# A macaron block's kernel: FFN weight scales from the maxima of their factors, eighteen idle matmuls at the head, the third group's n1 rows turned by VectorE, and new orders on every engine

## The edit

The scale of W1 and of W2 no longer comes from the product's largest entry but from a bound on it, made of the factors' largest entries and the length of the sum; VectorE takes these maxima from the loaded factors. Each half of W2 is scaled and split straight from PSUM, with its sign folded into the scale. The loads come in another order (the first two tiles of x ahead of all weights, Wa behind x's groups 2 and 4). The head has 18 idle matmuls in place of 8. The n1 rows of the third group (group 2) leave `DIRECT`. The orders of TensorE, ScalarE, VectorE and GpSimd are written anew from the head to the tail; of these only TensorE's beginning and end and VectorE's beginning are shown.

```diff
-    DIRECT = {1: (0, 1, 2), 2: (0,), 3: (LAST - 1, LAST)}
+    DIRECT = {1: (0, 1), 2: (0,), 3: (LAST - 1, LAST)}
-    WARM_UP = 8
+    WARM_UP = 18
...
-    ORDER = [("busy", WARM_UP), ("w1", 0), ("w1", 1), ("w2", 0, 0), ("w2", 0, 1), ("peak1", 0), ("w2", 0, 2),
-             ("rows0", 0), ("rows0", 1), ("scale1", 0), ("w2", 0, 3), ("w2", 1, 0), ("w2", 1, 1), ("w2", 1, 2),
-             ("w2", 1, 3), ("tile0", 0), ("peak2", 0), ("tile0", 1), ("scale2", 0), ("leaves1", 0, 0),
-             ("leaves1", 0, 1), ("ffn1", 0, 0), ("peaks", 0), ("ffn1", 0, 1), ("scales", 0), ("rows1", 1, 0),
+    ORDER = [("busy", WARM_UP), ("w1", 0), ("rows0", 0), ("rows0", 1), ("peak1", 0), ("w1", 1), ("scale1", 0),
+             ("w2", 0, 0), ("w2", 0, 1), ("w2", 0, 2), ("peak2", 0), ("w2", 0, 3), ("tile0", 0), ("tile0", 1),
+             ("scale2", 0), ("w2", 1, 0), ("w2", 1, 1), ("w2", 1, 2), ("w2", 1, 3), ("leaves1", 0, 0),
+             ("leaves1", 0, 1), ("ffn1", 0, 0), ("ffn1", 0, 1), ("peaks", 0), ("rows1", 1, 0), ("rows1", 1, 1),
...
-             ("leaves3", 3, 0), ("leaves3", 3, 1), ("logits3", 4, 0), ("ffn3", 3, 0), ("ffn3", 3, 1), ("ffn3", 3, 2),
-             ("leaves3", 4, 0), ("leaves3", 4, 1), ("ffn3", 3, 3), ("ffn3", 4, 0), ("ffn3", 4, 1)]
+             ("ffn3", 2, 1), ("logits3", 4, 0), ("ffn3", 2, 2), ("leaves3", 3, 0), ("leaves3", 3, 1), ("ffn3", 2, 3),
+             ("leaves3", 4, 0), ("leaves3", 4, 1), ("ffn3", 3, 0), ("ffn3", 3, 1), ("ffn3", 3, 2), ("ffn3", 3, 3),
+             ("ffn3", 4, 0), ("ffn3", 4, 1)]
...
+            load(0)
             load_routers()
             load_wq(0)
-            load(0)
             load_wq(1)
+            load_wout(0)
             load_leaves()
-            load_wout(0)
             load_wout(1)
             load(1)
             load_wx()
-            load_wa()
             load(2)
             load(4)
+            load_wa()
             load(3)
+            move_squares(1, 2)
...
             def w1_hi():
+                act.wait_ge(w1_product, 1)
                 weights_hi(W1_READY, [(w1h[:, :, 0:NODES], psum[:, W1_BANKS, 0:NODES], W_1)])
-            def sign_w2():
-                act.wait_ge(w2_product, 2)
-                act.wait_ge(sign_read, 2)
-
-                nc.scalar.activation(w2_s[:, 1, :], psum[:, W2_BANKS[1], :], ACT.Copy, scale=sign[:, :])\
-                  .then_inc(w2_signed, 1)
-
-            def w2_hi():
-                act.wait_ge(w2_signed, 1)
-                weights_hi(W2_READY, [(w2h[:, :, :], w2_s, W_2)])
+            def w2_hi(j):
+                act.wait_ge(w2_scaled, KL)
+                act.wait_ge(w2_product, j + 1)
+                nc.scalar.activation(w2h[:, j, :], psum[:, W2_BANKS[j], :], ACT.Copy, scale=w2_scales[:, j:j + 1])\
+                  .then_inc(w2_hi_made, 1)
...
+            def bound(ready, cols, halves, other):
+
+                first = halves[0]
+                row_peaks(ready, factor_row[:, first:first + 3], 3)
+                link(nc.vector.scalar_tensor_tensor(peak_row[:, cols], factor_row[:, first:first + 1],
+                                                    factor_row[:, first + 1:first + 2],
+                                                    factor_row[:, other:other + 1], ALU.max, ALU.mult))
...
-            def w1_peak():
-                dve.wait_ge(w1_product, 1)
-                nc.vector.reduce_max(peak[:, W1_COL], psum[:, W1_BANKS, 0:NODES], AX.XY,
-                                     apply_absolute_value=True).then_inc(peaked, 1)
+            def factor_peak(col, w, semaphore):
+                nc.vector.reduce_max(factors[:, col:col + 1], w, AX.XY, apply_absolute_value=True)\
+                  .then_inc(semaphore, 1)
...
+            def w2_lo(j):
+                dve.wait_ge(w2_hi_made, j + 1)
+                nc.vector.scalar_tensor_tensor(w2l[:, j, :], psum[:, W2_BANKS[j], :], w2_scales[:, j:j + 1],
+                                               w2h[:, j, :], ALU.mult, ALU.subtract).then_inc(w2_lo_made, 1)
...
-            w1_peak()
+            b_peak()
+            routers_peak()
+            wq_peak(0)
             decay_bias()
-            w1_scale()
+            wq_peak(1)
+            wout_peak(0)
             first_rows_lo(0)
             first_rows_lo(1)
-            row_stats(1, 1, 0)
+            w1_scale()
+            leaves_peak()
+            wout_peak(1)
+            for t in range(3):
+                row_stats(1, 1, t)
             w1_lo()
...
+            for t in range(3):
+                transpose_squares(1, 2, t)
+            gate_weights_lo(1)
+            transpose_squares(1, 2, 3)
```

More of the change, by code:

```diff
@@ L420, in _ @@
             row_scales(1, 2)
-            normalise_row(1, 2, 0)
+            for t in range(4):
+                normalise_row(1, 2, t)
             for t in range(4):
                 columns_lo(2, 0, t)
+            for t in range(4):
+                columns_lo(1, 2, t)
             row_scales(1, 3)
-            for t in range(1, 4):
-                normalise_row(1, 2, t)
             row_scales(2, 1)
             row_shift(2, 1)
-            for t in range(4):
+            for t in range(3):
                 normalise_row(1, 3, t)
-            for t in range(4):
+            columns_lo(2, 1, 0)
+            normalise_row(1, 3, 3)
+            for t in range(1, 4):
                 columns_lo(2, 1, t)
             row_scales(2, 2)
-            columns_lo(1, 3, 0)
-            columns_lo(1, 3, 1)
             row_shift(2, 2)
-            columns_lo(1, 3, 2)
-            columns_lo(1, 3, 3)
+            for t in range(4):
+                columns_lo(1, 3, t)
+            row_scales(3, 0)
+            row_shift(3, 0)
             row_scales(1, 4)
-            row_scales(3, 0)
+            for t in range(3):
+                columns_lo(3, 0, t)
             normalise_row(1, 4, 0)
             normalise_row(1, 4, 1)
-            row_shift(3, 0)
             for t in range(4):
                 columns_lo(2, 2, t)
-            for t in range(4):
-                columns_lo(3, 0, t)
             row_scales(2, 3)
+            columns_lo(3, 0, 3)
             row_shift(2, 3)
@@ L452, in _ @@
             row_scales(3, 1)
-            columns_lo(2, 3, 0)
             row_shift(3, 1)
-            for t in range(1, 4):
+            for t in range(4):
                 columns_lo(2, 3, t)
-            columns_lo(3, 1, 0)
-            columns_lo(3, 1, 1)
             row_scales(2, 4)
-            columns_lo(3, 1, 2)
-            columns_lo(3, 1, 3)
             row_shift(2, 4)
+            for t in range(4):
+                columns_lo(3, 1, t)
             row_scales(3, 2)
@@ L647, in _ @@
             w1_hi()
-            sign_w2()
+            wx_peak()
             tanh_1(0, 0)
-            w2_hi()
+            w2_hi(0)
+            w2_hi(1)
             leaves1_hi(0, 0)
             leaves1_hi(0, 1)
-            wx_peak()
             wa_peak()
-            gate_weights_hi(0)
             for t in range(4):
                 rows_hi(1, 1, t)
+            gate_weights_hi(0)
+            gate_weights_hi(1)
             norm_row(2, 0, 0)
             norm_row(2, 0, 1)
-            gate_weights_hi(1)
-            for t in range(4):
-                rows_hi(2, 0, t)
             tanh_1(1, 0)
+            rows_hi(2, 0, 0)
+            rows_hi(2, 0, 1)
             tanh_1(1, 1)
+            rows_hi(2, 0, 2)
+            rows_hi(2, 0, 3)
             gate_weights_hi(2)
@@ L667, in _ @@
             r_gate(0, 0)
-            r_decay(0, 0)
+            i_gate(0, 0)
+            i_gate(0, 1)
             leaves1_hi(1, 0)
@@ L671, in _ @@
             r_gate(0, 1)
-            i_gate(0, 0)
-            i_gate(0, 1)
-            r_square(0, 0)
             for t in range(4):
-                rows_hi(1, 2, t)
+                columns_hi(1, 2, t)
+            tanh_1(2, 0)
+            r_decay(0, 0)
             r_decay(0, 1)
-            r_gate(0, 2)
             for t in range(4):
                 norm_row(2, 1, t)
-            r_decay(0, 2)
-            tanh_1(2, 0)
             tanh_1(2, 1)
+            r_gate(0, 2)
             r_gate(0, 3)
-            i_gate(0, 2)
             leaves1_hi(2, 0)
             leaves1_hi(2, 1)
+            r_decay(0, 2)
+            r_decay(0, 3)
+            i_gate(0, 2)
             i_gate(0, 3)
-            r_square(0, 1)
-            r_square(0, 2)
-            r_decay(0, 3)
+            for t in range(3):
+                r_square(0, t)
+            for t in range(4):
+                columns_hi(2, 1, t)
             r_square(0, 3)
-            columns_hi(2, 1, 0)
-            columns_hi(2, 1, 1)
             for t in range(4):
                 r_rest(0, t)
-            columns_hi(2, 1, 2)
-            columns_hi(2, 1, 3)
             roots(0)
@@ L701, in _ @@
             r_gate(1, 1)
+            columns_hi(1, 3, 0)
+            columns_hi(1, 3, 1)
+            i_gate(1, 0)
+            columns_hi(1, 3, 2)
             r_decay(1, 0)
```

(437 more changed lines are left out.)

142 lines of the change are left out of this document (60 added, 82 removed), and 35 rows, old and new, of the table ORDER.

## The program it belongs to

```python
x = x + 0.5 * ffn(layernorm(x))
x = x + recurrence(layernorm(x))
x = x + 0.5 * ffn(layernorm(x))            # the same weights as the first

def ffn(x):
    gate = sigmoid((x @ Wq.T) @ routers.T)             # 255 nodes
    leaf_prob = product of gate or 1 - gate down a tree of depth 8    # 256 leaves
    return (leaf_prob @ leaf_values) @ Wout_w.T + Wout_b

def recurrence(x):
    r, i = sigmoid(x @ Wa.T + ba), sigmoid(x @ Wx.T + bx)
    at = sigmoid(Lam) * exp(-r * log(8))
    y[t] = at[t] * y[t - 1] + sqrt(1 - at[t] ** 2) * (i * x)[t]       # along the 2048 tokens
```

## Where the time went without the edit

| | before |
|---|---|
| runs | 244.41, 245.12 and 264.41 us, median 245.12 |
| profiled execution | 244.89 us, span 243.1 us on the slowest core |
| spans of the 8 cores | 238.8 to 243.1 us |
| TensorE busy (matmuls) | 221.1 us, 91% of the span |
| VectorE busy | 188.8 us, 78% |
| ScalarE busy | 168.2 us, 69% |
| GpSimd busy | 89.0 us, 37% |
| read from and written to HBM | 9.44 and 4.19 MB |

### Its profile

One profiled execution on the slowest core, in us unless ns is written; L12 is line 12 of the kernel. 1 busy time (PEld: TensorE's weight loads), 2 busy tenths in 40 slices (PEclk: granted clock), 3 DMA queues, 4 the chain that ended last, 5 costly groups with the idle time before them and its releaser, 6 DMA issues. The chain is left out here.

```text
span 243.1 us, 3918 instructions; the slowest of 8 cores (238.8 to 243.1 us)
## 1 busy us (share of the span) xinstructions
PE 221.1 (91%) x1334; PEld 140.1 (58%) x1334; DVE 188.8 (78%) x477; ACT 168.2 (69%) x275; POOL 89.0 (37%) x127
## 2 busy tenths in 40 slices
PE   5399947999999999999999999999998989896993
PEld 5386432579488444665446574446847678475740
DVE  3024979899898987379769997998498999983683
ACT  2501237498457895797896989979998899865510
POOL 1061006483825073940850214407404084072400
PEclk9999995799999999999999999999999999999999
DMA  5999970000001643007303042150034620040036
GB/s 113 214 306 330 323 269 3 0 0 3 1 0 19 157 69 108 0 3 177 81 0 88 4 88 85 21 154 0 0 89 74 186 87 3 0 162 13 0 118 230
DMA packets 10821, 21.75 MB, mean 89 GB/s; under 512 B 1073, under 2 KB 2609, under 8 KB 10546
## 3 DMA queue, kind: packets, MB, share of 16 engines
q1 hardware_dynamic: 10656, 21.50, 32.2%
q10 hardware_dynamic: 146, 0.01, 0.0%
HBM read 9.44 MB, written 4.19 MB: 56 GB/s over the span
## 5 line engine op out<-in xcount | busy, mean ns | idle before, releaser
L886 DVE BATCH_NORM_STATS2 stats<-resid 128x6 f32<-128x512 f32 x48 | 31.1, 682 | 4.6 <-DMA resid<-in_x 4.3
L567 ACT ACTIVATE norm<-resid,shift,rstd 128x512 f32<-128x512 f32 x32 | 27.7, 933 | 6.0 <-POOL shift L376 5.8
L403 POOL TENSOR_TENSOR n2l<-cols,n2h 128x512 f16<-128x512 f32 (+1 forms) x20 | 19.8, 1015 | 30.2 <-ACT n2h L575 29.4
L1429 PE MATMUL psum<-n2h,wxh 128*128 128x512 f16 (+1 forms) x80 | 25.8, 336 | 0.0
L1429 PE MATMUL psum<-n2h,wxl 128*128 128x512 f16 (+1 forms) x80 | 25.8, 336 | 0.0
L1429 PE MATMUL psum<-n2h,wal 128*128 128x512 f16 (+1 forms) x80 | 25.4, 336 | 0.0
L1429 PE MATMUL psum<-n2h,wah 128*128 128x512 f16 (+1 forms) x80 | 25.4, 336 | 0.0
L366 POOL TENSOR_SCALAR var_eps<-moments 128x4 f32<-128x4 f32 (+1 forms) x15 | 3.0, 198 | 57.0 <-DVE moments L891 56.8
L403 POOL TENSOR_TENSOR n3l<-norm,n3h 128x512 f16<-128x512 f32 (+1 forms) x12 | 12.5, 1066 | 20.8 <-ACT n3h L575 20.8
L1435 PE MATMUL psum<-n2l,wxh 128*128 128x512 f16 (+1 forms) x80 | 19.0, 337 | 0.0
L1435 PE MATMUL psum<-n2l,wah 128*128 128x512 f16 (+1 forms) x80 | 18.8, 336 | 0.0
(11 more groups left out here) (149 smaller groups left out, 566.4 us busy)
## 6 DMA issues: line engine op xcount, KB each, us to landing
out_x<-resid SPq DMA_DIRECT2D x7, 512.0 KB, 3.4
resid<-in_x SPq DMA_DIRECT2D x3, 1024.0 KB, 19.8
cols<-squares_b SPq DMA_DIRECT2D x12, 256.0 KB, 4.4
norm<-squares SPq DMA_DIRECT2D x12, 256.0 KB, 4.4
norm<-in_w_q SPq DMA_DIRECT2D x2, 512.0 KB, 10.6
resid<-in_x SPq DMA_DIRECT2D x2, 512.0 KB, 16.2
norm<-in_w_out SPq DMA_DIRECT2D x2, 512.0 KB, 11.3
state<-in_w_x SPq DMA_DIRECT2D x1, 1024.0 KB, 17.1
```

What stands on the lines that cost most here:

```text
L403: nc.gpsimd.tensor_tensor(split_view(nl[n][:, k, :], g), by_token(columns_of(n, g), g, k), split_view(nh[n][:, k, :], g), ALU.subtract).th ...
L567: nc.scalar.activation(to, of, ACT.Identity, bias=shift[n][:, at:at + 1], scale=rstd[n][:, at:at + 1]).then_inc(normed[n], 1)
L886: nc.vector.bn_stats(stats[n][:, at, :], resid[:, at, :]).then_inc(stat[n], 1)
L1429: nc.tensor.matmul(o, *pairs_[q], start=(q == 0), stop=False)
```

## Expected

The prediction took TensorE to bound the kernel between head and tail. Head about 5 us, transposes 1.9 and tail 0.5 made 7.4 us, less 1 us for new waits, giving 238.7 us, range 234.5 to 243.0.

## Measured

The kernel now needs 4.9% more time.

The changed kernel takes 257.2 us (median of four runs, 256.18 to 257.96), the kernel before 246.0 us in the four runs beside it, one of them at 264.41 us; the ratio is 1.049, with a 95% interval of 1.036 to 1.062. It is slower, and the time lies far outside the predicted range.

What follows compares the result with a forecast made beforehand.

Steps and rivals of the forecast that it cites:

- TensorE bounds the kernel between head and tail: Between head and tail: TensorE sets the time, 48.4 of 50 us busy in one late stretch.
- W1's first passes were slow because the engine had waited, though the record said 1.00; longer idle work would save 1.5 us: Head: W1's first passes read as slow after a 3.73 us wait; longer idle work saves about 1.5 us.
- The load order costs about 1.5 us: Head: loading x in front of Wq takes back about what the longer idle work saves, about 1.5 us.
- Head about 5 us: Head: W2's second half fills the tree wait, first FFN matmul some 3 us sooner; no clock fall, 2 us more.
- The wait at the tree: Head: TensorE's 2.94 us wait for the tree, to be filled by W2's second half, about 5 us of work.
- the clock of 0.70 from 40 to 50 us: Head: granted clock should no longer fall to 0.70 over 40 to 50 us, saving 2 us more.
- Transposes 1.9 us: In a full TensorE stretch: sixteen transposes leave TensorE for VectorE and a DMA, saving 1.9 us.
- tail 0.5 us: Tail: more FFN tiles behind the last logits may fill part of a 1.97 us wait, saving 0.5 us.
- 1 us off for new waits: Whole kernel: 1 us taken off the gain, as ScalarE is busy 46.8 of 50 us late and all orders are new.
- The other side: the gain runs out in the middle, 244 us: Middle: VectorE and ScalarE set the pace, head's gain gone by the tail, 244 us; no separate chance given.

Runs made afterwards that it cites:

- the pause: Changed kernel with its 18 idle matmuls, W1's first product also waiting for the leaf values, against the kernel before: 242.91 us, ratio 0.990.

## Looking back

### Why the prediction was wrong

The main cause of the outcome is the ten further idle matmuls, whose results nobody reads, at the head of TensorE's work. They keep TensorE at its full rate up to W1 (the product of Wq and the routers), so that dense fp32 products of real data begin at the full clock on all eight cores. Then the chip takes one or more pairs of cores from a granted 1.00 to 0.81, for about 160 us of a span that is 231 to 234 us without it. The changed kernel with the old count of 8 idle matmuls took 237.25 us (0.965 of before, 0.959 to 0.972) where the change took 257.2; the kernel before with 18 took 264.38 us. In the profiled execution of the changed kernel the pair that fell needed 253.8 and 254.8 us and the other six cores 230.9 to 233.8.

The runs point to the full clock at the start of real products as the link, and not to the idle matmuls as such. With idle matmuls of zeros the kernel still took 258.24 us. With the 18 kept and W1 held back by 3.2 to 7.1 us, so that its first passes ran at a granted 0.50, it took 242.91, and one of its nine executions had low pairs. With W1's operands replaced by zeros, which leaves W1 out, the fall moved from 14.5 to 23.8 us, behind the products of W2 (leaf values and Wout). That the count of idle matmuls decides is shown; that it works by the full clock at the start is argued from these three runs. The held-back W1 also came later and further apart on the cores, and with 8 idle matmuls one core of eight did begin W1 at the full rate (3.68 us for its first half) and kept its clock.

The Trainium skill, "TensorE: Matmul & The Clock Gate", section "Seeing it yourself", tells of a peak-current limiter that sets 13/16 of the clock once three cores of a die run dense matmuls, and that doesn't trip on zeros. By that rule 0.81 is this limiter, and its dependence on data agrees with W1 of zeros leaving 14 to 15 us at 1.00. The page has a whole die fall and stay low as long as the load lasts. Here pairs of cores fell, one pair of a die and not the other, and the clock came back under full load at 174.7 us; with 8 idle matmuls all eight cores ran this work in four executions and none was low. In these points the measurement decides.

Point by point:

- *TensorE bounds the kernel between head and tail.* Right, and it is what made the low clock so dear: from 100 to 174 us the low core did 351 passes without a gap, another core 412.
- *W1's first passes were slow because the engine had waited, though the record said 1.00; longer idle work would save 1.5 us.* The reading was right: with 8 idle matmuls core 3's record shows 0.50 there, and W1's first half takes 5.15 us in place of 3.61. Right as a local saving, too: the first matmul of the recurrence's gates came at 48.2 us in the mean of the change's six undisturbed cores, and at 49.6 us in the mean of the cores with 8 idle matmuls. **This is the step that failed as a term of the sum**: it was booked as 1.5 us gained and nothing lost, and what came with it was some 20 us on the cores that set the time.
- *The load order costs about 1.5 us.* Mis-sized, as far as W1's start shows it: W1 began at 9.72 us in the mean of the cores before (8.40 to 11.45), at 10.06 us after (9.12 to 11.20), and at 10.44 us with the new order and 8 idle matmuls. That is 0.3 to 0.7 us later.
- *Head about 5 us.* Right where the clock stayed: the first gate matmul came at 53.6 us in the mean of the cores before and at 48.2 us in that of the six undisturbed cores after, 5.4 us sooner. The wait at the tree went from 2.94 to 0.51 us (core 4), and the clock of 0.70 from 40 to 50 us is gone there.
- *Transposes 1.9 us, tail 0.5 us, 1 us off for new waits.* Too small in sum: from the first gate matmul to the end the cores took 187.9 us before (core 0) and 184.3 us after (core 0), 3.6 us less in place of 1.4. Sixteen transposes fewer gave 2.1 us of TensorE (8.3 to 6.2 us on core 4), near the forecast. The wait for the last normalised rows went from 1.97 to some 0.7 us, 1.3 us in place of 0.5. The 1 us of new waits doesn't show.
- *The other side: the gain runs out in the middle, 244 us.* The wrong rival. The engines kept pace wherever the clock stayed at 1.00. A rival on the clock was to be had: one of the three runs of the kernel before stood at 264.41 us, and the changed term acted on the clock.

Without the ten further idle matmuls and their 1.5 us the forecast would have been 240.2 us, a gain of 4.9 us; measured was 237.25 us, 8.8 us less than the undisturbed executions of the kernel before beside it (median 246.02). So the other mechanisms held, and in sum they gave nearly twice what they were booked at. That 238.7 us lies close to 237.25 is luck.

What stays open is why the low clock is rare when W1 begins at 0.50 (none of four executions with 8 idle matmuls, one of nine with the pause), although W2's real products follow at 1.00 in those too. Either the step in load from nothing to full-rate real work counts, or that the cores take it in time with one another; with a cold start both are softened. No run separates them. Nor is it known what brings the low clock to the kernel before in 6 of its 19 executions beside the experiments.

### What to carry to other kernels

On a kernel that uses all cores, look at every core's span and granted clock before reading anything else: here six cores were 4% faster than before and two set a time 5% slower. Idle matmuls that keep TensorE warm for a first dense burst were a trade here, 1.4 us at the head against a lower clock for most of the kernel; change their number alone and in several executions, also down. Look at the clocks of an old kernel's run that stands far above its others: here such runs had pairs mostly near 0.87, and the change made that the rule.

### What the runs showed of the hardware

Where a trace caught the low clock it lasted about 160 us and then ended, with TensorE busy throughout at its end: from 14.5 to 174.7 us in the change, and from 23.8 to 183.2 us in the kernel with W1 of zeros, both read from the mixed windows. The kernel before with 18 idle matmuls and the change with idle matmuls of zeros agree, at 159 to 160 us on each of their eight low cores. But this length isn't fixed: an execution of the change with the pause had two cores at a mean clock of 0.807 and 0.815 over 276.4 and 273.1 us, which is low nearly from end to end, where a stretch of 160 us gives means of 0.86 to 0.88. No trace of it was kept. The low clock comes to both cores of a pair, and which pairs it takes differs from one execution to the next.

A granted clock of 1.00 at the head of a record can be stale. With 8 idle matmuls two cores of one execution ran W1 at the same slow pace, one under a recorded 1.00 and one under 0.50 (core 0, then core 1; TensorE alone, clock, DMA share, GB/s):

```profile
12.00:13.00 1.00, 1.00 (x4) 1.00 1.03 246
12.00:13.00 1.00, 1.00 (x4) 0.50 0.99 406
```

Their first halves took 5.55 and 5.37 us. On core 4 of that execution, where the first half took 3.68 us, W1's passes came at 6 in a microsecond. The time of passes of one shape tells the rate where the record doesn't.
